# Handing out three parts of the attention factors with one bf16 product an edge tile, summed by VectorE

## The chip, the cores and the metric

One core of a Trainium2 chip runs the whole program. The metric is the device time of one execution in microseconds (us), the median of several runs. The engines are TensorE (PE; its weight loads are listed apart as PEld), VectorE (DVE), ScalarE (ACT), GpSimd (POOL), and SyncE (SP), which here only issues DMAs. Each engine runs its own instructions in order; semaphores tie them together.

## The reference, cut to what matters

The program is four layers on 12500 nodes with 256 features: graph attention with 8 heads over 212500 edges sorted by target node, a dense mixture of 8 experts, a mean over neighbours, and a routed mixture of experts. The change touches the attention, which the kernel computes in one stage with the dense mixture:

```python
h = einsum('ni,hio->hno', x, W)                       # x is normalised
attn_src = einsum('hno,ho->hn', h, a_src[..., 0])
attn_dst = einsum('hno,ho->hn', h, a_dst[..., 0])
edge_attn = leaky_relu(attn_src[:, src] + attn_dst[:, dst], 0.2)
e = exp(edge_attn - max(edge_attn))
out = segment_sum(e / (segment_sum(e, dst)[dst] + 1e-10) * h[:, src], dst) + x
```

With leaky_relu(a) = max(a, 0.2a), the exponential of an edge is the larger of two products, each of a factor of the source node with a factor of the target node. So a node carries 16 factors (8 heads, two slopes) for each side, and an edge's 8 weights come from 16 multiplications and 8 maxima.

## The kernel before, in words

The nodes are in 98 tiles of 128, the edges in tiles of 128 that follow the sorted targets. A node tile has 18 edge tiles in its normal window, which are worked on in four quarters of 5, 4, 5 and 4 edge tiles (`QUARTERS`). Earlier stages leave in HBM a table of source rows (256 values and 16 factors each) and in SBUF the target factors of all nodes, split into three bf16 parts whose sum is the fp32 value: `q3[node, tile, part, 16]`.

`attend_mix` is the fused stage. It has 49 groups of two node tiles. A group has 8 slots e = 0 to 7; slot e does one expert's part of the dense mixture for group q, and one quarter of the edges of the node tiles two groups on (`Slot(q, e)`: e = 0 and 4 start a tile, so slots 0, 2, 4, 6 have 5 edge tiles and 1, 3, 5, 7 have 4). Sixteen slots of edges run alone ahead of group 0, so the edges end with group 46, and 47 groups carry both. All orders are written out by hand.

For the edges of one slot:
- SP stages the edge lists (`stage`), POOL gathers the source rows into `m_ring` (`gather`), five or four indirect DMAs.
- DVE builds `ST` (`build_ST`, L1286), 128 x 128 of zeros and ones an edge tile in bf16, target nodes by edges, stored so that the columns of one edge tile lie 4 or 5 elements apart; and `S` (`build_S`, L1294), its transpose in fp32.
- PE hands the target factors out to the edges (`hand_out`, L1509): for each edge tile three products with the same `ST` as weights, 16 columns each, added up in PSUM (`psE`, two buffers). 15 or 12 weight loads and products a slot.
- DVE weighs (`weigh`): it multiplies `psE` with the gathered factors into `f` (L1310), takes the maximum of the two slopes (L1314), and scales the gathered rows with it into `V` (L1316).
- PE sums `S` times `V` into the node tile (`sum_up`, L1522).

For the dense mixture of a slot PE has three layers of 12 products in three passes of split fp32 (`layer1`, `layer2`, `layer3`, all L534), ACT the two ReLUs (`relu1`, L1632; `relu2`, L1643), and DVE the low halves of the split (`low_h1`: the cast L1329 and a difference, L522; `low_h2`: L522) and the weighted sum of the experts (`add`, L1423), which frees `psY` for the next `layer3`.

The orders in slot e of a group are
- PE: `layer1(e+1)`, `hand_out(e+1)`, `layer3(e-2)`, `layer2(e)`, `sum_up(e-1)`; in slot 0 `layer1(0)`, `turn_weights` (which needs the softmax weights from `softmax_end`, L1402), `hand_out(1)`, the previous group's `layer3(6)`, `sum_up(-1)`, `output_bias`, `layer1(1)`, `layer2(0)`.
- DVE: `low_h1(e)`, `build_ST(e+2)`, `low_h2(e-1)`, `weigh(e)`, `build_S(e+2)`, `add(e-2)`, and between them the softmax and normalisation of the next group (slots 1 to 7); in slot 0 `start_sum` (L1411) comes last.
- ACT: `relu1(e+1)`, `relu2(e)`.

`layer2(e)` waits for `low_h1(e)`, `layer3(e-2)` for `add(e-3)` and `low_h2(e-2)`, `hand_out(s)` for `ST(s)` and until the multiplication of slot s-2 has read `psE`.

Of the kernel before, what the change touches and what calls it, by code (L numbers as in the profile page):

```python
# [13 lines left out]
AX = mybir.AxisListType  # L14
ADD, SUB, MUL, MAX, MIN = ALU.add, ALU.subtract, ALU.mult, ALU.max, ALU.min
# [4 lines left out]
D = 256  # L20
KB = D // P
E = 212500
H = 8
# [31 lines left out]
TA = D + 2 * H  # L55
# [19 lines left out]
def build(nc, a, out, scratch):  # L75

    top = ExitStack()
    with top:
# [36 lines left out]
        with ExitStack() as first:  # L115
            k["W1"], k["W2"], k["Wo"] = (Split(sbuf, first, f"m{n}", [P, NX, KB, D]) for n in ("W1", "W2", "Wo"))
            k["Wr"] = sbuf(first, "mWr", [P, KB, NX])
            k["bo"] = sbuf(first, "mbo", [NX, D])
            k["br"] = sbuf(first, "mbr", [P, NX])
            k["bn_s"] = [sbuf(first, f"bn_s{i}", [P, NX * KB]) for i in range(2)]  # L120
            k["bn_b"] = [sbuf(first, f"bn_b{i}", [P, NX * KB]) for i in range(2)]
            k["q3"] = sbuf(first, "q3", [P, NT, 3, 2 * H], BF16)
            k["corr"] = sbuf(first, "corr", [P, NT, H])
            with ExitStack() as early:
                k["sd"] = sbuf(early, "sd", [P, NT, 2 * H])
                k["q"] = sbuf(early, "q", [P, NT + 1, 2 * H])
                k["amax"] = sbuf(early, "amax", [P, H])
                k["over_row"] = sbuf(early, "over_row", [1, P])
                phase(prepare, a, k, scratch)
                phase(project_attention, a, k, scratch)  # L130
                phase(bounds, a, k, scratch)
                phase(overflow, k, scratch)
            phase(attend_mix, a, k, scratch)
# [957 lines left out]
def at_least(eng, one, count):  # L1091

    if not (isinstance(count, int) and count <= 0):
        eng.wait_ge(one, count)


def attend_mix(nc, a, k, scratch, ctx, sem, sbuf, psum):
# [18 lines left out]
    ST = [sbuf(ctx, f"m_ST{i}", [P, P, QUARTERS[i]], BF16) for i in pair]  # L1116
    V = [sbuf(ctx, f"m_V{i}", [P, QUARTERS[i], NA]) for i in pair]
    f = sbuf(ctx, "m_f", [P, big, 2 * H])
# [23 lines left out]
    psE = [psum(ctx, f"m_psE{i}") for i in pair]  # L1142
    ps_acc = [psum(ctx, f"m_acc{i}") for i in pair]

    def s_(name):
        return sem(ctx, "m_" + name)
    const = s_("const")
    staged = [s_(f"staged{c}") for c in range(4)]
    gathered = [sem(ctx, f"m_gathered{c}", pool_dma=True) for c in range(4)]
    nodes_ok, S_ok, ST_ok, E_ok, f_ok, w_ok, V_ok, summed, U_ok = map(s_, (  # L1150
        "nodes_ok", "S_ok", "ST_ok", "E_ok", "f_ok", "w_ok", "V_ok", "summed", "U_ok"))
    g_in = [s_(f"g_in{i}") for i in pair]
    g_free, over_ok, den_ok, rec_ok, att_ok, x1_ok = map(s_, ("g_free", "over_ok", "den_ok", "rec_ok", "att_ok", "x1_ok"))
    st_ok, mv_ok, ve_ok, rs_ok, xl_ok = map(s_, ("st_ok", "mv_ok", "ve_ok", "rs_ok", "xl_ok"))
# [20 lines left out]
    with nc.Block() as block:  # L1175
# [92 lines left out]
        def _(v):  # L1268
# [31 lines left out]
            def weigh(s):  # L1300


                if not s.exists:
                    return
                size = s.size
                v.wait_ge(E_ok, s.a + 1)
                v.wait_ge(gathered[s.c], s.n * (16 * size) + 16 * size)
                e = psE[s.side][:, 0:size * 16].rearrange("p (t c) -> p t c", t=size)
                got = ring[:, s.first:s.first + size, :]
                nc.vector.tensor_tensor(f[:, 0:size, :], e, got[:, :, D:TA], MUL).then_inc(f_ok, 1)  # L1310
                v.wait_ge(f_ok, s.a + 1)
                at_least(v, summed, s.a - 1)
                to = V[s.side]
                nc.vector.tensor_tensor(to[:, 0:size, D:NA], f[:, 0:size, 0:H], f[:, 0:size, H:2 * H], MAX).then_inc(w_ok, 1)  # L1314
                v.wait_ge(w_ok, s.a + 1)
                nc.vector.tensor_tensor(  # L1316
                    to[:, 0:size, 0:D].rearrange("p t (h o) -> p t h o", h=H),
                    got[:, :, 0:D].rearrange("p t (h o) -> p t h o", h=H),
                    to[:, 0:size, D:NA].rearrange("p t (h x) -> p t h x", x=1).to_broadcast([P, size, H, HD]),
                    MUL).then_inc(V_ok, 1)  # L1320
# [115 lines left out]
            for q in starts:  # L1436
                for e in range(NX):
                    weigh(Slot(q, e))
                    if q.n == -1:
                        if e == 1:  # L1440
                            attended(g0)
                            front_start(g0, 1)
                        if e == 2:
                            front_end(g0, 1)
                        if e == 3:
                            low_XT(g0)
                            softmax_start(g0)
                        if e == 4:
                            softmax_end(g0)
                    build_ST(Slot(q, e + 2))  # L1450
                    build_S(Slot(q, e + 2))

            def body(q, before, after):

                for e in range(NX):
# [5 lines left out]
                    elif before:  # L1461
                        low_h2(q.prev(), NX - 1)
                    weigh(Slot(q, e))
                    if e:
                        build_S(Slot(q, e + 2))
# [34 lines left out]
        def _(pe):  # L1500
            def hand_out(s):

                if not s.exists:
                    return
                pe.wait_ge(ST_ok, s.a + 1)
                at_least(pe, f_ok, s.a - 1)
                for j in range(s.size):
                    for i in (2, 1, 0):
                        last_i = nc.tensor.matmul(psE[s.side][:, j * 16:j * 16 + 2 * H], ST[s.side][:, :, j],  # L1509
                                                  k["q3"][:, s.n, i, :], start=i == 2, stop=i == 0)  # L1510
                last_i.then_inc(E_ok, 1)

            def sum_up(s):
# [57 lines left out]
            def layer3(q, e):  # L1571
# [5 lines left out]
                last_i.then_inc(y_ps, 1)  # L1577

            hand_out(Slot(starts[0], 0))
            for q in starts:  # L1580
                for e in range(NX):
                    hand_out(Slot(q, e + 1))
                    if q.n == -1 and e == 3:
                        turn(g0, XL, 1, T_ok)
                        router(g0)
                    sum_up(Slot(q, e - 1))

            def body(q, before, after):
                pe.wait_ge(XT_low, q.n + 1)
                layer1(q, 0)  # L1590
                turn_weights(q)
                for e in range(NX):
                    if 0 < e < NX - 1:
                        layer1(q, e + 1)
                    hand_out(Slot(q, e + 1))
                    if e > 1:
                        layer3(q, e - 2)
                    elif before:
                        layer3(q.prev(), NX - 2 + e)
                    if e == 5 and after:  # L1600

                        pe.wait_ge(acc_ok, q.n + 1)
                        turn(q.next(), XL, q.n * 2 + 2, T_ok)
                    if e == 6 and after:
                        router(q.next())
                    if e == 0:
                        sum_up(Slot(q, -1))
                        output_bias(q)
                        layer1(q, 1)
                    layer2(q, e)  # L1610
                    if e:
                        sum_up(Slot(q, e - 1))
# [937 lines left out]
```

## Time and profile before

| | |
|---|---|
| time, median of 3 runs | 6364.5 us (6361.77 to 6368.09) |
| the profiled execution's own time | 6367.77 us |
| its span, from first to last instruction | 6365.9 us |
| PE busy in the span | 4966.5 us (78%) |
| DVE busy | 3976.5 us (62%) |
| POOL busy | 4158.5 us (65%) |
| ACT busy | 1755.5 us (28%) |
| granted TensorE clock, mean | 0.886 |

The fused stage runs from about 430 to 3300 us of the span. The page's forty slices are 159 us each, and the stage is slices 3 to 20; in these the digits for PE are 9 nearly throughout, those for DVE 8, for POOL 7. A busy PE is not yet PE at its peak, because products overlap; what counts is that the next product starts where the one before lets it. The list of waits tells which engine stands still for which.

### The profile page before, as it was taken

What the parts mean: (1) busy time and instruction counts of PE and PEld (TensorE: products, weight loads), DVE (VectorE), ACT (ScalarE), POOL (GpSimd) and SP (SyncE); (2) the same over time, 40 slices, a digit from 0 to 9 for tenths busy, and PEclk for the clock granted to TensorE, in tenths of its full rate; (3) what the DMA queues carried; (4) which work ended last, traced back from release to release, by engine and by line L of the source; (5) the groups of instructions that cost most, each with busy time, mean ns of one, the idle gap of its engine ahead of it and who ended that gap; (6) DMA issues with size and microseconds to landing.
All of it is one profiled execution on the core that took longest, in us unless ns stands there. A gap on an engine that the chain in (4) does not pass through costs nothing. (4 is left out here: it accounts for less than half of the span.)

```text
span 6365.9 us, 102080 instructions
## 1 busy us (share of the span) xinstructions
PE 4966.5 (78%) x33831; PEld 4443.7 (70%) x33832; DVE 3976.5 (62%) x9818; ACT 1755.5 (28%) x4052; POOL 4158.5 (65%) x4039
## 2 busy tenths in 40 slices
PE   4427999999999999999985666666666666665887
PEld 3326999999999999999984554454545544554887
DVE  6526898888888898888863333333333433334776
ACT  2202444444444444444440000000000000002554
POOL 1347777777777777777727777777777777771111
PEclk9658999999999999999997877787777777777999
DMA  6555555656555655666524444444444444443221
GB/s 189 154 153 148 164 164 160 163 163 167 158 161 166 165 164 160 163 164 165 159 76 129 127 136 128 127 128 134 126 123 122 126 120 118 119 120 106 69 79 50
DMA packets 639158, 877.60 MB, mean 138 GB/s; under 512 B 254782, under 2 KB 447376, under 8 KB 638050
## 3 DMA queue, kind: packets, MB, share of 16 engines
q0 software_dynamic: 183392, 501.66, 27.0%
q1 hardware_dynamic: 424972, 334.16, 19.4%
q10 hardware_dynamic: 30326, 35.87, 1.7%
q8 instruction: 253, 4.15, 0.3%
q14 instruction: 215, 1.76, 0.1%
HBM read 766.70 MB, written 155.49 MB: 145 GB/s over the span
## 5 line engine op out<-in xcount | busy, mean ns | idle before, releaser
L1241 POOL DMA_INDIRECT m_ring<-tab_a,m_src x1764 | 1994.1, 1130 | 675.1 <-issue 501.7
L1859 POOL DMA_INDIRECT eb_rows<-tab_b,eb_src x1764 | 1712.5, 971 | 541.1 <-issue 537.1
L2100 PE MATMUL eb_acc<-eb_rows,eb_S 128*128 128x257 f32 x3528 | 1133.2, 492 | 511.2 <-DMA eb_rows<-tab_b,eb_src 509.8
L2100 PEld LDWEIGHTS eb_acc<-eb_rows,eb_S 128*128 128x128 f32 x3528 | 886.4, 256 | 719.1 <-DMA eb_rows<-tab_b,eb_src 534.6
L1522 PE MATMUL m_acc<-m_V,m_S 128*128 128x264 f32 x3528 | 864.7, 391 | 0.0
L1926 DVE TENSOR_TENSOR eb_sum<-eb_acc,eb_sum 128x257 f32<-128x257 f32 x98 | 41.8, 426 | 1238.4 <-PE eb_acc L2100 1238.4
L1522 PEld LDWEIGHTS m_acc<-m_V,m_S 128*128 128x128 f32 x3528 | 648.9, 192 | 94.2
L1643 ACT ACTIVATE mh_high<-m_ps,bn_b,bn_s 128x256 fp32r<-128x256 f32 x784 | 441.3, 563 | 755.7 <-PE m_ps L534 752.5
L522 DVE TENSOR_TENSOR mh_low<-mh_full,mh_high 128x512 fp32r<-128x512 f32 x784 | 544.2, 694 | 109.5 <-ACT mh_full L1643 75.2
L1632 ACT ACTIVATE mh_full<-m_ps,bn_b,bn_s 128x256 f32<-128x256 f32 x784 | 400.5, 563 | 665.3 <-DVE mh_low L522 346.7
L1316 DVE TENSOR_TENSOR m_V<-m_ring,m_V 128x1280 f32<-128x1280 f32 (+1 forms) x392 | 532.8, 1359 | 13.4
L2178 ACT COPY rGT<-r_ps_g 128x512 f32<-128x512 f32 x98 | 52.6, 589 | 1577.3 <-PE r_ps_g L2110 1547.2
L1643 ACT ACTIVATE mh_full<-m_ps,bn_b,bn_s 128x256 f32<-128x256 f32 x784 | 441.2, 563 | 0.0
L2313 POOL DMA_INDIRECT out_dram<-xYR,xtok x76 | 74.8, 984 | 496.0 <-DVE xYR L2366 484.4
L1423 DVE SCALAR_TENSOR_TENSOR macc<-m_psY,mwg,macc 128x256 f32<-128x256 f32 x784 | 341.0, 476 | 62.3 <-PE m_psY L534 62.3
L534 PE MATMUL m_ps<-mXT_low,mW_high 128*128 128x256 f32 x1568 | 375.8, 321 | 0.0
L1908 DVE TENSOR_TENSOR eb_S<-eb_nodes,eb_dst 128x1152 f32<-128x1152 f32 x196 | 258.9, 1362 | 158.1 <-DMA eb_dst<-dst_p 156.4
L534 PE MATMUL m_psY<-mWo_low,mh_high 128*128 128x256 f32 x1568 | 344.1, 301 | 8.7 <-DVE macc L1423 8.7
L534 PE MATMUL m_ps<-mh_low,mW_high 128*128 128x256 f32 x1568 | 318.2, 284 | 2.4 <-ACT mh_full L1643 1.3
L534 PE MATMUL m_psY<-mWo_high,mh_low 128*128 128x256 f32 x1568 | 313.1, 280 | 0.0
L534 PE MATMUL m_ps<-mXT_high,mW_low 128*128 128x256 f32 x1568 | 312.5, 281 | 0.0
L534 PE MATMUL m_psY<-mWo_high,mh_high 128*128 128x256 f32 x1568 | 312.3, 280 | 0.0
(372 smaller groups left out, 10305.1 us busy)
## 6 DMA issues: line engine op xcount, KB each, us to landing
m_dstb<-dst_p SPq DMA_DIRECT2D x196, 320.0 KB
m_dstb<-dst_p SPq DMA_DIRECT2D x196, 256.0 KB
buf<-empty SPq DMA_DIRECT2D x49, 771.0 KB
m_ring<-tab_a,m_src POOLq DMA_INDIRECT x1764
eb_rows<-tab_b,eb_src POOLq DMA_INDIRECT x1764, 2.8
xw_stage<-in_L_ffn_w_dram ACTq DMA_DIRECT2D x16, 1024.0 KB, 8.2
over<-b_blank SPq DMA_DIRECT2D x9, 1452.0 KB, 15.3
mOV<-over SPq DMA_DIRECT2D x49, 264.0 KB, 4.8
```

The costliest lines, as they stand in the source:

```text
L522: return nc.vector.tensor_tensor(low, full, high.bitcast(FP32), SUB)
L534: last = nc.tensor.matmul(out, x[i], y[j], start=n == 0, stop=n == len(steps) - 1)
L1241: gp.indirect_dma_start(out=ring[:, j, :], out_offset=None, in_=scratch["tab_a"], in_offset=bass.IndirectOffsetOnAxis(ap=src[:, j:j + 1], ...
L1316: nc.vector.tensor_tensor(to[:, 0:size, 0:D].rearrange("p t (h o) -> p t h o", h=H), got[:, :, 0:D].rearrange("p t (h o) -> p t h o", h=H) ...
L1423: nc.vector.scalar_tensor_tensor(acc[p][:, j, :], psY[:, j * D:(j + 1) * D], wg[p][:, j, e:e + 1], acc[p][:, j, :], MUL, ADD).then_inc(y_o ...
L1522: last_i = nc.tensor.matmul(ps_acc[s.par][:, 0:NA], S[:, s.first + j, :], V[s.side][:, j, :], start=s.first + j == 0, stop=s.first + j == ...
L1632: ins = nc.scalar.activation(hf1[:, m, :], ps1[:, m * T2:(m + 1) * T2], ACT.Relu, bias=bn_b[0][:, c:c + 1], scale=bn_s[0][:, c:c + 1])
L1643: ins = nc.scalar.activation(part[:, m, :], ps2[:, m * T2:(m + 1) * T2], ACT.Relu, bias=bn_b[1][:, c:c + 1], scale=bn_s[1][:, c:c + 1])
L1859: gp.indirect_dma_start(out=rows_[q.par][j][:, t, 0:D], out_offset=None, in_=scratch["tab_b"], in_offset=bass.IndirectOffsetOnAxis(ap=src_ ...
L1908: return nc.vector.tensor_tensor(to, numbers[:, :].rearrange("p (x n) -> p x n", x=1).to_broadcast([P, n, P]), dst.rearrange("p (t y) -> p ...
L2100: last_i = nc.tensor.matmul(ps_acc[j][:, 0:NR], S[q.par][j][:, t, :], rows_[q.par][j][:, t, :], start=t == 0, stop=t == WT - 1)
L2313: gp.indirect_dma_start(out=out, out_offset=bass.IndirectOffsetOnAxis(ap=tok[:, j:j + 1], axis=0), in_=YR[:, j, :], in_offset=None, bounds ...
```

## The change

The three products of 16 columns an edge tile become one of 48, with the three parts side by side in PSUM instead of added there. VectorE first adds the three parts into `f` (a reduction whose inner step is 16 elements, 64 bytes, in PSUM), waits for itself on a new semaphore `e_ok`, and then multiplies `f` in place with the gathered factors. `psE` is free for the next but one `hand_out` after the reduction instead of after the multiplication.

```diff
-                e = psE[s.side][:, 0:size * 16].rearrange("p (t c) -> p t c", t=size)
                 got = ring[:, s.first:s.first + size, :]
-                nc.vector.tensor_tensor(f[:, 0:size, :], e, got[:, :, D:TA], MUL).then_inc(f_ok, 1)
+                nc.vector.tensor_reduce(f[:, 0:size, :], psE[s.side][:, 0:size * (6 * H)].rearrange("p (t i c) -> p t c i", t=size, i=3),
+                                        AX.X, ADD).then_inc(e_ok, 1)
+                v.wait_ge(e_ok, s.a + 1)
+                nc.vector.tensor_tensor(f[:, 0:size, :], f[:, 0:size, :], got[:, :, D:TA], MUL).then_inc(f_ok, 1)
                 v.wait_ge(f_ok, s.a + 1)
```

```diff
                 pe.wait_ge(ST_ok, s.a + 1)
-                at_least(pe, f_ok, s.a - 1)
+                at_least(pe, e_ok, s.a - 1)
                 for j in range(s.size):
-                    for i in (2, 1, 0):
-                        last_i = nc.tensor.matmul(psE[s.side][:, j * 16:j * 16 + 2 * H], ST[s.side][:, :, j],
-                                                  k["q3"][:, s.n, i, :], start=i == 2, stop=i == 0)
+                    last_i = nc.tensor.matmul(psE[s.side][:, j * (6 * H):(j + 1) * (6 * H)], ST[s.side][:, :, j],
+                                              k["q3"][:, s.n, :, :].rearrange("p i c -> p (i c)"), start=True, stop=True)
                 last_i.then_inc(E_ok, 1)
```

The rest of the diff declares the semaphore.

## Rows read from the trace of the kernel before

**Rows 1.** Busy us: stretch, length, PE, PEld, DVE, ACT, POOL; clock, DMA share, GB/s
```profile
545.00:3258.00 2713.00, 2705.38 (x22878) 2542.94 (x22876) 2398.51 (x5117) 1200.18 (x2547) 2029.54 (x1875) 1.00 0.59 161
```

**Rows 2.** Waits from 1000 to 3100 us: who for whom, total, times, longest
```profile
POOL m_ring L1241 <- DMA m_dstb<-dst_p: 128.8, 105, 3.0
DVE mh_high L1329 <- ACT mh_full L1632: 71.0, 37, 1.9
```

**Rows 3.** PE in order of time: start, length, line, out<-in, shape, count
```profile
1844.94 0.57 PE L1509 MATMUL m_psE<-q,m_ST 128*128 128x16 bf16 x12
1845.36 0.48 PE L534 MATMUL m_psY<-mWo_low,mh_high 128*128 128x256 f32 x2
...
1851.42 0.77 PE L1509 MATMUL m_psE<-q,m_ST 128*128 128x16 bf16 x15
1852.05 0.48 PE L534 MATMUL m_psY<-mWo_low,mh_high 128*128 128x256 f32 x2
1852.37 0.40 PE L534 MATMUL m_psY<-mWo_high,mh_low 128*128 128x256 f32 x2
1852.60 0.40 PE L534 MATMUL m_psY<-mWo_high,mh_high 128*128 128x256 f32 x2
...
1872.08 0.38 PE L1546 MATMUL m_psT<-ident,mwg 128*8 128x128 f32 x2
```

**Rows 4.** DVE by line and form, whole span: count, busy us, mean ns, idle before
```profile
L1310 DVE TENSOR_TENSOR m_f<-m_psE,m_ring 128x80 f32<-128x80 f32 x196 | 45.4, 232 | 35.7 <-DMA m_ring<-tab_a,m_src 35.7
L1310 DVE TENSOR_TENSOR m_f<-m_psE,m_ring 128x64 f32<-128x64 f32 x196 | 42.0, 214 | 8.8 <-DMA m_ring<-tab_a,m_src 8.8
```

**Rows 5.** The reductions, and a product read with a step, same view
```profile
L404 DVE TENSOR_REDUCE w_att<-w_tmp 128x8 f32<-128x256 f32 x4 | 1.7, 420 | 0.1
L802 DVE TENSOR_REDUCE b_one<-b_ps_u 1x1 f32<-1x128 f32 x2 | 0.6, 280 | 0.9 <-PE b_ps_u L896 0.9
L727 DVE TENSOR_REDUCE b_u<-b_bb 128x98 f32<-128x784 f32 x1 | 1.0, 970 | 0.0
L426 DVE TENSOR_REDUCE amax<-sd 128x8 f32<-128x784 f32 x1 | 1.5, 1460 | 13.7 <-ACT sd L480 13.7
L772 DVE TENSOR_TENSOR b_ST<-b_dst,b_node 128x384 f32<-128x384 int32 x24 | 20.5, 867 | 20.0 <-DMA b_dst<-dst_p 15.5 <-issue 2.2
```

**Rows 6.** DVE in order of time in the same group: start, length, idle before
```profile
1820.00 0.69 DVE L1411 TENSOR_TENSOR macc<-mR,m_psT 128x512 f32<-128x512 f32 x1 [0.23 <-PE m_psT L1552]
...
1824.90 0.70 DVE L522 TENSOR_TENSOR mh_low<-mh_full,mh_high 128x512 fp32r<-128x512 f32 x1 [0.75 <-ACT mh_full L1643]
...
1832.02 0.23 DVE L1310 TENSOR_TENSOR m_f<-m_psE,m_ring 128x80 f32<-128x80 f32 x1
1832.29 0.20 DVE L1314 TENSOR_TENSOR m_V<-m_f 128x40 f32<-128x40 f32 x1
...
1850.39 0.87 DVE L1423 SCALAR_TENSOR_TENSOR macc<-m_psY,mwg,macc 128x256 f32<-128x256 f32 x2
...
1865.36 0.69 DVE L522 TENSOR_TENSOR mh_low<-mh_full,mh_high 128x512 fp32r<-128x512 f32 x1 [0.35 <-ACT mh_full L1643]
...
1869.37 0.17 DVE L1402 TENSOR_TENSOR mwg<-mlg,mls 128x16 f32<-128x16 f32 x1
...
1877.29 0.69 DVE L1411 TENSOR_TENSOR macc<-mR,m_psT 128x512 f32<-128x512 f32 x1 [0.23 <-PE m_psT L1552]
```

**Rows 7.** A wait of PE for DVE in the first group, in order of time
```profile
588.64 0.80 PE L534 MATMUL m_psY<-mWo_low,mh_high 128*128 128x256 f32 x2 [6.49 <-DVE macc L1423]
589.23 0.63 PE L534 MATMUL m_psY<-mWo_high,mh_low 128*128 128x256 f32 x2
589.66 0.63 PE L534 MATMUL m_psY<-mWo_high,mh_high 128*128 128x256 f32 x2
...
587.71 0.87 DVE L1423 SCALAR_TENSOR_TENSOR macc<-m_psY,mwg,macc 128x256 f32<-128x256 f32 x2
```

More of the change, by code:

```diff
@@ L1149, in attend_mix @@
     gathered = [sem(ctx, f"m_gathered{c}", pool_dma=True) for c in range(4)]
-    nodes_ok, S_ok, ST_ok, E_ok, f_ok, w_ok, V_ok, summed, U_ok = map(s_, (
-        "nodes_ok", "S_ok", "ST_ok", "E_ok", "f_ok", "w_ok", "V_ok", "summed", "U_ok"))
+    nodes_ok, S_ok, ST_ok, E_ok, e_ok, f_ok, w_ok, V_ok, summed, U_ok = map(s_, (
+        "nodes_ok", "S_ok", "ST_ok", "E_ok", "e_ok", "f_ok", "w_ok", "V_ok", "summed", "U_ok"))
     g_in = [s_(f"g_in{i}") for i in pair]
```

## The prediction

> **What bounds the kernel now.** I read the busy times of the fused stage first, then the waits, then one group in order of time. From 545 to 3258 us PE is busy 2705.38 of 2713 us at the full clock, DVE 2398.51 and POOL 2029.54 [rows 1]. In the list of waits no row names PE as the waiting engine above a few tenths a group; ACT, POOL and DVE wait [rows 2]. So PE sets the pace, and time taken off PE is time won, as long as nothing that PE waits for comes late. A group lasts from one `start_sum` to the next: 1877.29 - 1820.00 = 57.29 us [rows 6]. DVE has 2398.51 / 2713 = 88% of that, 50.6 us, so only 6.6 us a group are free there, in places that matter below. POOL's busy share is 75%, but issuing between its gathers isn't counted as busy; what shows its room is its wait for staged lists, 128.8 us in the 36.6 groups of 2100 us, 3.5 us a group [rows 2]. Three engines within a few us of each other: a gain of 5% on one is not simply a gain.
>
> **What the change takes off PE.** `hand_out` of a 4-tile slot takes 1845.36 - 1844.94 = 0.42 us for 12 products, one of a 5-tile slot 1852.05 - 1851.42 = 0.63 us for 15 [rows 3]: 0.035 and 0.042 us for a weight load with its product. Four and five remain. At the same price each they take 0.14 and 0.21 us; this saves 0.28 and 0.42 us a slot, 4 x 0.70 = 2.80 us a group. The products grow from 16 to 48 columns. The dense layers pass two products of 256 columns every 0.23 us (1852.37 to 1852.60 [rows 3]), so 0.46 ns a column; 32 more columns are at most 0.015 us a product if nothing of them lies beside the next weight load, and then the savings are 0.22 and 0.345 us. I take the first, since a product of 256 columns in 0.117 us hides its own load entirely. If PE stayed the pace, 47 groups x 2.80 = 132 us would be won.
>
> **What it puts on DVE.** One reduction a slot, 240 elements in and 80 out (5 tiles) or 192 and 64. Reductions of neighbouring elements took 280 ns for 128 elements from PSUM and 420 for 256 [rows 5], so 1.09 ns an element: 402 and 350 ns. The new one reads with a step of 64 bytes, from PSUM. No row has both. With a step of 64 bytes, from SBUF, a reduction of 784 elements took 1460 ns, against 970 for the same number side by side [rows 5]: 0.625 ns more an element, +150 and +120. L772 reads with a step of 72 bytes and took 867 ns for 384 elements; side by side these would be 280 + 256 x 1.09 = 560, so +0.80 ns an element, +192 and +154 [rows 5]. Below the price of neighbouring elements I see nothing that would bring it. I take the price of L426, the row that shares operation, type and step; the ends are the price without the step and that of L772. Behind the reduction DVE waits for its own semaphore: from L1310's end to L1314, which waits in the same way, 0.04 us pass (1832.25 to 1832.29 [rows 6]). The multiplication stays what it is (232 and 214 ns [rows 4]), but for reading SBUF instead of PSUM. So a slot of DVE grows by w5 = 0.59 and w4 = 0.51 us, 4.4 us a group; without a price on the step by 0.44 and 0.39, by L772's by 0.63 and 0.54. Queued behind this wait are the rest of `weigh`, `build_S`, `add` and the whole order of DVE; `sum_up`, `layer3` and `layer2` wait for these. Freeing `psE` one operation earlier gives nothing: `hand_out` doesn't wait now. SP and POOL get no instruction; the lists of slot s are staged after an earlier `weigh`, so POOL follows DVE, with 3.5 us to spare.
>
> The Trainium skill speaks against the change here: "Advanced Engine Details and Errata", section Memory Cachelines, gives PSUM lines of 8 bytes, SBUF lines of 16, and wants at least two hits on a line. L426 and L772 bear it out for SBUF; for PSUM no run here shows it, and by it the step would cost what I take or more.
>
> **Where it lands.** The question is how late DVE comes to what PE waits for. DVE is back in step with PE once a group, in slot 1: `low_h1(1)` waits 71.0 / 37 = 1.92 us for ACT [rows 2], and `low_h2(0)` 0.75 us for `relu2(0)` at 1824.90 [rows 6], both set by PE's products just before. From there DVE runs with no real pause until 1865.36 [rows 6]. Two of its results on the way are wanted early:
> - Chain A, to `layer3(3)` in slot 5, which starts at 1852.05 [rows 3] and needs `add(2)`, done at 1850.39 + 0.87 = 1851.26 [rows 6]. Room 0.79 us, less 0.06 that a waiting PE needs after DVE's end (588.58 to 588.64 [rows 7]): 0.73. On the chain lie `weigh` of slots 1 to 4, 2 x 0.51 + 2 x 0.59 = 2.19 us more. So this part of the group becomes 2.19 - 0.73 = 1.46 us longer than it is, whatever PE saves inside it. Outside it PE still saves the `hand_out` of slots 6, 7 and 0: 0.28 + 0.42 + 0.28 = 0.98. Sum: +0.48 us a group.
> - Chain B, to `turn_weights` at the start of the next group, 1872.08 [rows 3], which needs the softmax weights, done at 1869.37 + 0.17 = 1869.54 [rows 6]. Room 2.54 - 0.06 = 2.48, and the pause of 0.35 us before 1865.36 [rows 6] is eaten first. On it lie `weigh` of slots 1 to 7, 4 x 0.51 + 3 x 0.59 = 3.81 us. Outside it PE saves slot 0 alone, 0.28. Sum: 3.81 - 0.35 - 2.48 - 0.28 = +0.70 us a group.
>
> The later of the two sets the group: 57.29 + 0.70 = 57.99 us. PE then waits 2.80 + 0.70 = 3.5 us a group, in a few pieces of about 1 us. All that DVE does later is covered by its pauses in slots 0 and 1. 47 groups have edges beside the dense mixture: 47 x 0.70 = +33 us. The 16 slots ahead of group 0 have DVE waiting for gathers (35.7 us before the 5-tile multiplications in the span [rows 4]); there the reductions are hidden, and if they weren't, 16 x 0.55 = 9 us would be the cost. The rest of the program is untouched. The profiled execution took 6367.77 us (span 6365.9, 1.9 us around it), 3.3 above the median of 6364.5; the sum is 6367.8 + 33 = 6401 against it, and **6397 us** against the median.
>
> **The rivals.**
> - *No price on the step in PSUM: no change.* Chain A: 2 x 0.39 + 2 x 0.44 = 1.66 - 0.73 - 0.98 = -0.05 us; chain B: 2.88 - 0.35 - 2.48 - 0.28 = -0.23. A decides, -2 us in all: 6362. With the dearer products (0.22 + 0.345 + 0.22 saved outside the chain) A is +0.14 and the time 6371. It decides from the point where the reduction of 240 elements takes under some 0.43 us. For it: PE puts 256 fp32 columns into PSUM in 0.117 us [rows 3], so PSUM is no slow memory in itself. Against it: both rows with such a step are dear, and the operation is the same.
> - *The step as dear as L772's:* w 0.63 and 0.54; chain B 4.05 - 3.11 = +0.94, +44 us: 6409.
> - *DVE's additions hidden, PE stays the pace: faster.* All of the 132 us would give 6232. It would need room of more than 1.66 + 1.82 us at chain A, where 0.73 is. A milder form, the reduction at half the price of a neighbouring one (w about 0.25), gives A 1.00 - 1.71 = -0.71, hence -33 us: 6331. No row shows a reduction that cheap.
> - *The clock.* After a wait of 6.49 us PE's pairs came every 0.43 us in place of 0.23 [rows 7], the lower of its two levels. If waits of about 1 us did that for 3 us in each group, 47 x 1.5 = 70 us more: 6467. Against it: the stage has clock 1.00 throughout [rows 1], and PE would still be busy for 94%.
> - *The change not doing what it says* (products of 48 columns that take as long as three of 16): DVE's chains stay, and the savings outside them go: A +1.46, +69 us, 6433. Against it: 0.46 ns a column.
>
> **How the numbers follow.** The dear step, L426's price up to L772's: 0.48, forecast 6397, from 6386 to 6409. No price on the step: 0.36, from 6354 to 6378. PE the pace in full or in part: 0.11, below 6352. Clock or dear products: 0.05, above 6430. The range 6355 to 6412 leaves out some 0.18. About 0.2% (12.7 us) is what a measurement of this kernel can tell from no change. Faster: 0.11 and 0.02 of the second case, 0.13. Slower: 0.48 less 0.01 of milder effect, and 0.05, 0.52. Same: the other 0.34 of the second case and that 0.01, 0.35. The forecast's own range is 6386 to 6409.
>
> **What would show it.** The reduction's row at about 550 and 470 ns (400 and 350 for the first rival); L1509 four or five times a slot and 0.14 to 0.28 us; PE idle of some 3 us a group before `layer3`, `layer2` and `turn_weights`, released by DVE's L1423, L522 and L1402, where there is none now; DVE busy above 93% of the stage; the group from 57.3 to about 58 us; POOL waiting a little longer for the lists. A group under 57 us, or PE still without waits, would make the chains wrong; a reduction of 400 ns and a group of 58 would mean a wait that I haven't seen.

## The result, and the profile after

The kernel after takes 6385.1 us (median of 10 runs, 6381.2 to 6394.2), the kernel before, run beside it, 6367.9 (10 runs): a ratio of 1.0028, 95% interval 1.0020 to 1.0037, 17 us slower. Forecast were 33 us, in a range that holds the measured time. The direction and the engine that decides were right, the direction with luck: the price that was to make the kernel slower isn't there, and a wait that I hadn't seen, with some smaller terms, made it slower in its place.

The stretch that [rows 1] shows of before, with the same columns:

```profile
545.00:3258.00 2713.00, 2600.64 (x19405) 2416.87 (x19403) 2523.64 (x5483) 1197.34 (x2534) 1990.52 (x1876) 1.00 0.61 161
```

In this stretch PE is busy for 105 us less and DVE for 125 more; DVE is at 93%, PE at 96% in place of 99.7%. The waits of 1000 to 3100 us (who for whom, total, times, longest), beside [rows 2]:

```profile
POOL m_ring L1241 <- DMA m_dstb<-dst_p: 179.4, 99, 4.4
PE m_ps L534 <- DVE mh_low L522: 56.8, 72, 1.4
PE m_psY L534 <- DVE macc L1425: 22.8, 46, 0.8
DVE mXM L1352 <- POOL mrs L1248: 6.8, 10, 1.2
```

PE waits for DVE now, 79.6 us in the 36.5 groups of this stretch, 2.2 us a group. Where: PE in order of time (start, length, line, shape, count, idle before it) in slots 3 to 5 of the group that [rows 3] shows:

```profile
1846.09 0.38 PE L1510 MATMUL m_psE<-q,m_ST 128*128 128x48 bf16 x5
1846.31 0.48 PE L534 MATMUL m_psY<-mWo_low,mh_high 128*128 128x256 f32 x2
...
1849.06 0.47 PE L534 MATMUL m_ps<-mh_low,mW_high 128*128 128x256 f32 x2 [1.08 <-DVE mh_low L522]
...
1854.16 0.31 PE L1510 MATMUL m_psE<-q,m_ST 128*128 128x48 bf16 x4
1854.32 0.48 PE L534 MATMUL m_psY<-mWo_low,mh_high 128*128 128x256 f32 x2
...
1861.97 0.51 PE L534 MATMUL m_psY<-mWo_low,mh_high 128*128 128x256 f32 x2 [0.54 <-DVE macc L1425]
```

`hand_out` takes 0.22 us for five products and 0.16 for four (start to the start of `layer3`), where [rows 3] had 0.63 and 0.42. PE gives it back in its waits before `layer2(3)` and `layer3(3)`. The new and the changed instructions of DVE, by line and form (count, busy us, mean ns, idle before):

```profile
L1309 DVE TENSOR_REDUCE m_f<-m_psE 128x80 f32<-128x240 f32 x188 | 74.8, 398 | 1.4 <-DMA m_ring<-tab_a,m_src 1.4
L1309 DVE TENSOR_REDUCE m_f<-m_psE 128x64 f32<-128x192 f32 x189 | 65.8, 348 | 4.7 <-DMA m_ring<-tab_a,m_src 4.7
L1312 DVE TENSOR_TENSOR m_f<-m_f,m_ring 128x80 f32<-128x80 f32 x188 | 45.6, 243 | 6.5
L1312 DVE TENSOR_TENSOR m_f<-m_f,m_ring 128x64 f32<-128x64 f32 x189 | 42.8, 226 | 6.5
```

The reduction costs 398 and 348 ns: what neighbouring elements cost, no more. I had taken 550 and 470.

For the time of a group I read an instruction that comes once in each of the 49 groups, the reciprocal of the softmax (count, duration, first and last start). Of before:

```profile
L1400 DVE RECIPROCAL mls<-mls x49: 165/166/167, 530.5 to 3286.0; 128x2 f32<-128x2 f32 x49
```

Of after:

```profile
L1402 DVE RECIPROCAL mls<-mls x49: 166/166/167, 533.0 to 3300.6; 128x2 f32<-128x2 f32 x49
```

From first to last: 2755.5 us before, 2767.6 after, 12.1 us more in 48 groups, 0.25 us each; another 2.5 us are lost ahead of the first, and 3.5 behind the last (3079.9 us to the end of the span before, 3083.4 after; in the first four experiments it was 3074.0 to 3087.7). But the groups aren't alike. By the starts of `start_sum`, of 44 groups (the third to the 46th) 12 take 58.0 to 58.7 us and the others 57.1 to 57.8; before all took 57.3 or 57.4. In the long ones DVE waits for POOL ahead of `back_end` (the row of mXM above). A group of 57.5 and one of 58.0 us, DVE and POOL in order of time:

```profile
1598.50 0.68 DVE L1413 TENSOR_TENSOR macc<-mR,m_psT 128x512 f32<-128x512 f32 x1
...
1610.15 0.42 POOL L1246 TENSOR_SCALAR mve<-mmv 128x2 f32<-128x2 f32 x1
1610.66 0.72 POOL L1248 TENSOR_TENSOR mrs<-mve,mhalf 128x2 f32<-128x2 f32 x1
1611.36 1.49 DVE L1318 TENSOR_TENSOR m_V<-m_ring,m_V 128x1280 f32<-128x1280 f32 x1
...
1656.00 0.67 DVE L1413 TENSOR_TENSOR macc<-mR,m_psT 128x512 f32<-128x512 f32 x1
...
1668.73 1.49 DVE L1318 TENSOR_TENSOR m_V<-m_ring,m_V 128x1280 f32<-128x1280 f32 x1
1668.78 1.52 POOL L1246 TENSOR_SCALAR mve<-mmv 128x2 f32<-128x2 f32 x1
1670.14 0.82 DVE L1294 TENSOR_TENSOR m_S<-m_nodes,m_dst 128x640 f32<-128x640 f32 x1
1670.38 1.16 POOL L1248 TENSOR_TENSOR mrs<-mve,mhalf 128x2 f32<-128x2 f32 x1
1671.58 0.74 DVE L1352 TENSOR_SCALAR mXM<-macc,mmv,mrs 128x256 f32<-128x256 f32 x2 [0.62 <-POOL mrs L1248]
...
1714.00 0.68 DVE L1413 TENSOR_TENSOR macc<-mR,m_psT 128x512 f32<-128x512 f32 x1
```

In the first, POOL's normalisation begins 11.65 us after `start_sum` and is done when `weigh`'s large multiplication (L1318) begins. In the second it begins 12.78 us after it, beside that multiplication, and its two instructions take 2.68 us in place of 1.14. In the kernel before it ended, as a mean of 35 groups, 2.75 us ahead of `back_end`. From 1000 to 3100 us nine of the ten long groups are of this kind: the first of the two instructions began inside L1318 and took 0.98 to 1.54 us, where it took 0.24 to 0.44 us in all 63 other cases. In the tenth it began only 15.18 us after `start_sum`.

### The profile page after: what moved, and what is told of

Read it like the earlier page. It is cut to its first block and busy times, and to the rows that moved or that the text cites. A ratio compares the mean times of both kernels' runs of the same rounds, so it can differ in the third digit from the quotient of the medians.

```text
span 6384.0 us, 95417 instructions
## 1 busy us (share of the span) xinstructions
PE 4887.3 (77%) x30303; PEld 4337.1 (68%) x30304; DVE 4112.6 (64%) x10210; ACT 1760.1 (28%) x4052; POOL 4116.0 (64%) x4039
## 5 line engine op out<-in xcount | busy, mean ns | idle before, releaser
L1241 POOL DMA_INDIRECT m_ring<-tab_a,m_src x1764 | 1947.2, 1104 | 728.5 <-issue 496.6
L522 DVE TENSOR_TENSOR mh_low<-mh_full,mh_high 128x512 fp32r<-128x512 f32 x784 | 541.7, 691 | 65.4 <-ACT mh_full L1644 52.0
L1318 DVE TENSOR_TENSOR m_V<-m_ring,m_V 128x1280 f32<-128x1280 f32 (+1 forms) x392 | 533.1, 1360 | 13.4
```

The source lines that it names most:

```text
L522: return nc.vector.tensor_tensor(low, full, high.bitcast(FP32), SUB)
L1241: gp.indirect_dma_start(out=ring[:, j, :], out_offset=None, in_=scratch["tab_a"], in_offset=bass.IndirectOffsetOnAxis(ap=src[:, j:j + 1], ...
L1318: nc.vector.tensor_tensor(to[:, 0:size, 0:D].rearrange("p t (h o) -> p t h o", h=H), got[:, :, 0:D].rearrange("p t (h o) -> p t h o", h=H) ...
```

## The experiments

The theory at first: DVE's chain A sets the group; its additions have the contiguous price, which alone gives 6362 to 6371 (the first rival of the prediction); and the late normalisation on POOL does the rest. The rivals: PE still sets the pace; or DVE's free 6.6 us hide what it got; or the long groups have another cause.

### Each half of the change alone

Without the reduction:

```diff
-                nc.vector.tensor_reduce(f[:, 0:size, :], psE[s.side][:, 0:size * (6 * H)].rearrange("p (t i c) -> p t c i", t=size, i=3),
-                                        AX.X, ADD).then_inc(e_ok, 1)
-                v.wait_ge(e_ok, s.a + 1)
-                nc.vector.tensor_tensor(f[:, 0:size, :], f[:, 0:size, :], got[:, :, D:TA], MUL).then_inc(f_ok, 1)
+                e = psE[s.side][:, 0:size * (6 * H)].rearrange("p (t c) -> p t c", t=size)
+                nc.vector.tensor_tensor(f[:, 0:size, :], e[:, :, 0:2 * H], got[:, :, D:TA], MUL).then_inc(f_ok, 1)
```

PE's wait for `e_ok` goes back to `f_ok` with it.

> The kernel after with its product of 48 columns, but without the reduction: VectorE multiplies the first of the three parts straight from PSUM. Left out is the sum of the other two parts, so the factors are less exact. PE saves as in the kernel after, DVE works as before. If chain A (DVE from slot 1 to add(2), for layer3 of slot 5) sets the group as soon as PE gets faster: of the 1.82 us that PE saves inside the chain only the room of 0.73 us counts, with the 0.98 us outside it 1.71 us a group, 47 groups, about -80 us: 6290. If PE stays the pace in spite of DVE: 2.8 us a group, -130 us: 6240. If the product of 48 columns were as dear as three of 16: no change, 6368.

6326.5 us, 0.9930 of before (0.9915 to 0.9945), -40 us: half of what chain A gives and a third of what PE saves. The waits tell where the other half went:

```profile
PE m_psY L534 <- DVE macc L1423: 20.4, 26, 0.8
DVE mXL L1350 <- POOL mrs L1248: 16.2, 26, 0.6
```

In 26 of 37 groups DVE waits 0.62 us for POOL's second normalisation, ahead of `front_end` in slot 4, which lies on chain A ahead of `add(2)`; and in 26 PE then waits for `add(2)`. By the starts of `start_sum` a group without that wait takes 55.7 to 55.8 us, as chain A says (57.3 - 1.71 = 55.6), one with it 56.4. PE isn't the pace here, and a wait for POOL lies on the chain.

Without the saving on PE:

```diff
-                    last_i = nc.tensor.matmul(psE[s.side][:, j * (6 * H):(j + 1) * (6 * H)], ST[s.side][:, :, j],
-                                              k["q3"][:, s.n, :, :].rearrange("p i c -> p (i c)"), start=True, stop=True)
+                    for i in (2, 1, 0):
+                        at = j * (6 * H) + i * (2 * H)
+                        last_i = nc.tensor.matmul(psE[s.side][:, at:at + 2 * H], ST[s.side][:, :, j],
+                                                  k["q3"][:, s.n, i, :], start=True, stop=True)
```

> The kernel after, but with three products of 16 columns an edge tile, each put beside the others in PSUM: the result is the same, PE does as many products as before, DVE does the reduction. If chain A sets the group, its four slots of reduction and wait (about 0.39 and 0.44 us) less the room of 0.73 us make a group 0.9 to 1.0 us longer, +45 us: 6413. If the 6.6 us a group in which DVE was free hide it: no change, 6368. If only the late normalisation on GpSimd (L1248) made the kernel after slower: about +12 us as there, 6380 to 6385.

6415.8 us, 1.0076 (1.0061 to 1.0092), +49 us. Its once-a-group row:

```profile
L1402 DVE RECIPROCAL mls<-mls x49: 165/166/167, 531.2 to 3333.7; 128x2 f32<-128x2 f32 x49
```

2802.5 us, 0.98 us a group more than before; chain A gives 0.93, and 0.05 more for the multiplication (L1312 is 11 and 12 ns longer than L1310 in [rows 4]). POOL is not late in it: its first normalisation ends 2.9 us ahead of `back_end`, and DVE waits twice for the second in the whole stretch. The list of waits shows little of what PE loses (4.9 us before `layer2` and 1.5 before `layer3` in 2100), and PE counts as busy for 2086.67 of the 2100 us; the starts of its steps show the loss. As means of 35 groups they are 0.21 us further apart than before from `layer3(1)` to `layer2(3)`, 0.32 from `layer3(2)` to `layer2(4)`, 0.30 from `hand_out(6)` to `layer3(3)`, 0.10 and 0.08 inside `layer2(3)` and `layer2(4)`, and nowhere else by more than 0.02. All of the loss lies between slot 3 and `layer3(3)`. So chain A, with the room of 0.73 us and the contiguous price, is shown by this run.

### The price of a step

Twelve reductions at the start of the program, with sums of 3 (240 and 480 elements) and of 32 (512 elements), stepped by 64 bytes (L246, L249) and side by side (L248, L250), from SBUF (`tile_no`) and PSUM (`ps_p`):

```diff
+                    step(nc.vector.tensor_reduce(to, x[:, 0:w].rearrange("p (t i c) -> p t c i", i=3, c=16), AX.X, ADD))
...
+                    step(nc.vector.tensor_reduce(to, x[:, 0:w].rearrange("p (c i) -> p c i", i=3), AX.X, ADD))
...
+                step(nc.vector.tensor_reduce(v1[:, 0:16], x[:, 0:512].rearrange("p (t c) -> p c t", c=16), AX.X, ADD))
+                step(nc.vector.tensor_reduce(v2[:, 0:16], x[:, 0:512].rearrange("p (c t) -> p c t", c=16), AX.X, ADD))
```

> The kernel after with twelve more reductions at the start of the program, of 240, 480 and 512 elements, side by side and with a step of 64 bytes, from SBUF and from PSUM. If the step costs in PSUM what it costs in SBUF, as forecast: 400 ns side by side and 550 with the step for 240 elements in both, 650 and 950 for 480. If PSUM has no price on the step, as the kernel after suggests: 400 and 400 from PSUM, 400 and 550 from SBUF. If the price of the other line came from something else than its step (its length of 16 sums of 49): no difference in either for the sums of three.

DVE in order of time (start, length, line, out<-in, shapes):

```profile
2.21 0.42 DVE L246 TENSOR_REDUCE v<-tile_no 128x80 f32<-128x240 f32 x1
2.67 0.40 DVE L248 TENSOR_REDUCE v<-tile_no 128x80 f32<-128x240 f32 x1
...
4.52 1.00 DVE L249 TENSOR_REDUCE v<-tile_no 128x16 f32<-128x512 f32 x1
5.56 0.69 DVE L250 TENSOR_REDUCE v<-tile_no 128x16 f32<-128x512 f32 x1
6.28 0.41 DVE L246 TENSOR_REDUCE v<-ps_p 128x80 f32<-128x240 f32 x1
6.72 0.41 DVE L248 TENSOR_REDUCE v<-ps_p 128x80 f32<-128x240 f32 x1
...
8.55 0.69 DVE L249 TENSOR_REDUCE v<-ps_p 128x16 f32<-128x512 f32 x1
9.27 0.69 DVE L250 TENSOR_REDUCE v<-ps_p 128x16 f32<-128x512 f32 x1
```

None of the expectations held as a whole (and L426 makes 8 maxima of 98, not 16 sums of 49 as I wrote there). The step costs 0.31 us in 512 elements (0.61 ns each, near the 0.625 of L426 in [rows 5]) only from SBUF and only in the long sums; in sums of 3 it costs 0.02 us in 240 elements and 0.04 in 480 even from SBUF, and from PSUM nothing in any of the three. Each form was measured once. There are two differences to the row I took the price from, the memory and the length of a sum, and each takes away nearly all of it.

### The normalisation on POOL

First I moved the wait on DVE: `back_end` a slot later.

```diff
-                    if e == 2 and before:
+                    if e == 3 and before:
                         back_end(q.prev(), q.n * 2 + 1)
```

> The kernel after with one edit: VectorE's back_end (mXM, L1352) is queued a slot later, in slot 3, so that it needn't wait for GpSimd's normalisation L1248. If that wait makes the long groups (58.2 us in a quarter of them against 57.3): these go, all groups have about 57.3 us, some -12 us against the kernel after: 6370 to 6375. If the long groups have another cause, of which the wait is only a sign: 6385 as the kernel after.

6400.1 us, 1.0052 (1.0038 to 1.0066): slower than the kernel after, which no theory had said. The wait had moved, not gone: `back_end` now stands ahead of `front_start` in slot 3, so the second normalisation begins later, and DVE waits for it in slot 4:

```profile
DVE mXL L1352 <- POOL mrs L1248: 23.2, 27, 1.2
PE m_psY L534 <- DVE macc L1425: 43.5, 36, 1.9
```

This run doesn't tell the theories apart. The next one leaves DVE's order alone and moves both normalisations on POOL between the second and the third gather of the same slot (measured from `start_sum` they begin 2.2 and 1.8 us earlier, as means of 36 groups); the same edit on the kernel before is its control.

```diff
                 for j in range(s.first, s.first + s.size):
+                    if between and j == s.first + 2:
+                        norm(*between)
                     gp.indirect_dma_start(...)
```

> The kernel after, with GpSimd's two normalisations a group between the second and the third gather of the slot in which they stood behind the last: about 2.5 us earlier, and VectorE's order as it was. If the wait of VectorE for them makes the long groups (58.2 us, a quarter of them): all groups take 57.3 us, 12 us less than the kernel after: 6370 to 6375. If the long groups have another cause: 6385.

> The earlier normalisations alone, on the kernel before. If TensorE sets that kernel's pace, so that VectorE's waits and delays there are hidden: no change, 6368 to 6372, and then 6361 of the earlier normalisations on the kernel after is a gain of the pair. If the late normalisation costs the kernel before as much as the kernel after: some 24 us less, 6345.

On the kernel after: 6360.8 us, 0.9981 of before (0.9972 to 0.9990). On the kernel before: 6362.0, 0.9996 (0.9987 to 1.0005), no change. So the earlier place is worth 0.0047 of 6367, 30 us (24 by the medians), on the kernel after, and nothing that can be told on the kernel before. The waits of DVE for POOL are gone from the first; what is left of PE's, and its once-a-group row:

```profile
PE m_ps L534 <- DVE mh_low L522: 45.0, 65, 1.2
PE m_psY L534 <- DVE macc L1430: 16.8, 37, 0.6
```

```profile
L1407 DVE RECIPROCAL mls<-mls x49: 165/166/167, 531.5 to 3271.2; 128x2 f32<-128x2 f32 x49
```

2739.7 us against 2767.6 after: 0.58 us a group, more than twice what the long groups had let me expect (12 x 0.9 / 44 = 0.25). The rest lies in groups that didn't wait; 35 of them take 57.06 us as a mean now, 57.60 in the kernel after. As a mean of 35 groups, DVE's stretch from `low_h2(0)` to the end of `add(2)` is 0.55 us shorter: 0.2 of it is the wait for POOL, 0.2 the copy L1331 of slot 4, which took 0.59 us in the kernel after and 0.39 here, and 0.13 are L522 and L1286 behind that copy.

But the change hadn't made these three longer. In slot 4 of the kernel before they take as long as in the kernel after (0.58, 0.74 and 0.61 us as means, and 0.59, 0.74 and 0.61), and in the run with DVE's half alone too. The copy of one group, with POOL's gather beside it, of before:

```profile
1844.07 0.95 POOL L1241 DMA_INDIRECT m_ring<-tab_a,m_src  x1 [0.30 <-issue]
1844.67 0.60 DVE L1329 CAST mh_high<-mh_full 128x512 fp32r<-128x512 f32 x1
```

Of after:

```profile
1623.34 0.95 POOL L1241 DMA_INDIRECT m_ring<-tab_a,m_src  x1 [0.30 <-issue]
1623.94 0.59 DVE L1331 CAST mh_high<-mh_full 128x512 fp32r<-128x512 f32 x1
```

And with the earlier normalisations on the kernel after:

```profile
1837.33 0.40 DVE L1336 CAST mh_high<-mh_full 128x512 fp32r<-128x512 f32 x1
```

The copy is long when a gather of POOL ends 0.26 to 0.40 us behind its start, and then it ends 0.24 to 0.26 us behind the gather. Of 2047 such copies, between 1000 and 3100 us of seven of these kernels, all 200 of this kind took 0.52 to 0.65 us, and none of the others more than 0.51. With the earlier normalisation POOL is in the normalisation's first instruction at that point, in all 36 groups from 1000 to 3100 us.

So of the 0.55 us a group (26 us in 47 groups) only 0.2 (9 us) is what the change cost by being late for `back_end`. The other 0.35 (some 16 us) is a price that the kernel before pays as well. There PE sets the pace and hides it, and so the control can't show it: in it the same stretch of DVE gets shorter too, from 26.45 to 26.27 us, and the time stays.

### DVE's order, and DVE's load

In each slot `add(e-2)` and `low_h1(e+1)` ahead of `weigh(e)` and `build_S(e+2)` (the main part of the edit):

```diff
+                    if e > 1:
+                        add(q, e - 2)
+                        if e < NX - 1:
+                            low_h1(q, e + 1)
+                        elif after:
+                            softmax_end(q.next())
                     weigh(Slot(q, e))
...
-                    if e > 1:
-                        add(q, e - 2)
```

> The kernel after with another order on VectorE: in each slot add of two slots before, low_h1 of the next slot and softmax_end stand ahead of weigh and build_S of this slot, in place of behind them. The work is the same. If chain A sets the group, add(2) no longer has weigh(4) and build_S(4) ahead of it, some 2.4 us of new room: then PE's saving counts until DVE's sum of work (some 55.5 us a group) or the next chain sets the end, down to -1.7 us a group, -80 us: 6290 to 6320. If VectorE's order doesn't matter, because its sum of work or GpSimd's gathers set the pace: 6385 as the kernel after.

6387.7 us, 1.0032 (1.0019 to 1.0046): nothing won. What the new order pushed back is late instead:

```profile
PE m_psT L1537 <- DVE mXL L1352: 58.1, 36, 2.3
PE m_psE L1515 <- DVE m_f L1309: 35.3, 62, 1.2
DVE mXM L1352 <- POOL mrs L1248: 16.8, 26, 1.2
```

PE waits 1.6 us a group for `front_end`'s result and 1.0 for the reduction of two slots before, which frees `psE`; none of that was there. The run doesn't decide on chain A; it shows that this order has no room either. Other orders were not tried.

So I took work off it. ScalarE, busy for 44% of the stage, writes the rounded half of h1 itself:

```diff
-                nc.vector.tensor_copy(h1[e % 2].high[:, :, :], hf1[:, :, :]).then_inc(h1_high, 1)
...
-                    ins = nc.scalar.activation(hf1[:, m, :], ps1[:, m * T2:(m + 1) * T2], ACT.Relu, ...)
+                    for part in (h1[e % 2].high, hf1):
+                        ins = nc.scalar.activation(part[:, m, :], ps1[:, m * T2:(m + 1) * T2], ACT.Relu, ...)
```

> The kernel after, but ScalarE writes the rounded half of h1 itself in relu1, as relu2 does for h2, and VectorE's copy L1331 (0.41 us and 0.04 us of waiting, eight times a group) falls away: 1.8 us off chain A, about as much as its four reductions put on. The result is the same. If chain A is what kept PE's saving from counting: of 1.82 us inside the chain 0.73 + 0.14 now count, with 0.98 outside 1.85 us a group, 47 groups, -87 us: 6280. If GpSimd's normalisation stops it as in the kernel without the reduction (groups of 56.4 us): -43 us, 6325. If relu1's longer work on ScalarE (1.1 in place of 0.55 us a tile) is late for layer2: 6385 or more.

> The same edit on the kernel before, where VectorE is 3.6 us a group freer by it. If PE sets that kernel's pace: no change, 6360 to 6370. If VectorE's chain already sets it: 6280 to 6300. If relu1's longer work is late for layer2: some 10 to 50 us more.

> Both edits on the kernel after: the rounded half of h1 on ScalarE, and the two normalisations earlier on GpSimd. If chain A and the late normalisation are all that stands against PE's saving: 1.85 us a group, 6280, and no group waits for GpSimd. If GpSimd's whole work (36 gathers of 1.25 us and more, and two normalisations) is the pace at 56.4 us a group: 6325 as without the earlier normalisation.

On the kernel after 6377.8 us, 1.0006 (0.9997 to 1.0015); with the earlier normalisations too 6325.2, 0.9924 (0.9909 to 0.9939); on the kernel before 6417.9, 1.0071 (1.0056 to 1.0086). So by the ratios DVE's load off chain A is worth 14 us alone (1.0028 to 1.0006), and 36 with the earlier normalisations (0.9981 to 0.9924), both less a wait that the edit adds (below). In the first of them DVE waits for POOL in nearly every group:

```profile
DVE mXL L1350 <- POOL mrs L1248: 21.2, 34, 0.6
DVE mXM L1350 <- POOL mrs L1248: 11.2, 18, 0.6
```

That the kernel before loses 45 us, though its DVE has 3.6 us a group less to do, fits a kernel whose pace PE sets, for the edit puts a wait on PE; it is the same in all three (here of the kernel before):

```profile
PE m_ps L534 <- ACT mh_full L1631: 23.3, 36, 0.7
```

0.65 us of the 0.74 by which its groups got longer: a `layer1` waits for the longer `relu1`. I took it for that of slot 0 first.

```diff
-                    for part in (h1[e % 2].high, hf1):
+                    for part in ((h1[e % 2].high, hf1) if e else (hf1,)):
```

> As the kernel with both edits (rounded half of h1 on ScalarE, normalisations earlier on GpSimd), but relu1 of the first slot of a group and VectorE's copy there stay as in the kernel after. If the 0.65 us a group in which TensorE's layer1(1) waited for the longer relu1(0) were on the path: 56.17 - 0.65 = 55.5 us a group, -31 us: 6295. If GpSimd's gathers, which now hardly ever wait for a list, are the pace at 56.2 us a group: 6325 as with both edits.

6314.9 us, 0.9919 (0.9904 to 0.9934), the same as without; the wait is still there, 24.8 us in 38 times. I had mistaken the slot: it stands before `layer1(2)`, in slot 1, right behind `layer1(1)` and `layer2(0)`, and needs `relu1(1)`. So with `e != 1` in place of `e`:

> As the kernel with both edits (rounded half of h1 on ScalarE, normalisations earlier on GpSimd), but relu1 of the second slot of a group, in place of the first, stays as in the kernel after: the wait of 0.65 us a group stands before layer1(2), which needs relu1(1). If that wait is on the path: 56.15 - 0.65 = 55.5 us a group, -31 us against the kernels with both edits (0.992 of the kernel before): 0.987, 6285 to 6295. If GpSimd's gathers are the pace at 56.2 us a group: the wait goes and the time stays, 0.992, 6315 to 6325.

6296.2 us, 0.9886 (0.9870 to 0.9903): faster than both kernels, 70 us less than the one before.

```profile
PE m_psY L534 <- DVE macc L1433: 17.2, 38, 0.5
DVE m_f L1314 <- DMA m_ring<-tab_a,m_src: 8.0, 12, 1.3
```

```profile
L1410 DVE RECIPROCAL mls<-mls x49: 165/166/167, 533.1 to 3209.4; 128x2 f32<-128x2 f32 x49
```

2676.3 us, 1.65 us a group less than before, of the 2.80 that PE saves. The wait for `relu1` is gone, 0.45 us a group for `add(2)` is left, and DVE begins to wait for gathers. No wait of POOL for a list is left in this kernel. That alone doesn't make POOL the next bound: none is left with the earlier normalisations on the kernel before either, and here POOL still waits for DVE's mean and variance (`mmv`) ahead of the normalisation, 27.2 us in 38 times. What bounds this kernel is open.

## Why the prediction came out as it did

- **PE's saving: right.** 0.41 and 0.26 us a slot measured, 0.42 and 0.28 forecast. A product of 48 columns takes 0.040 to 0.044 us with its load, one of 16 took 0.035 to 0.042: the columns cost next to nothing, and the dearer product is out.
- **PE no longer the pace; chain A: right.** [rows 6] and [rows 3] gave 1852.05 - 1824.90 = 27.15 us from `low_h2(0)` to `layer3(3)`; as a mean of 35 groups it is 27.18 before, 28.37 after, 28.18 with DVE's half alone. PE's waits are in front of `layer2` and `layer3`, 2.2 us a group by the list and 2.9 by the starts (`hand_out` gives 2.66 us and the group is 0.27 longer); forecast were 3.5. Outside the chain PE saves 0.91 us a group (30.15 to 29.24), 0.98 forecast.
- **The price of the step: wrong, and this is the term that made +33 of the sum's -2.** I took 150 and 120 ns for a step of 64 bytes from L426 in [rows 5]. Measured: 0. That row shares operation, type and step, but reads SBUF and reduces 98 elements to one where the new one reads PSUM and sums 3; I had weighed the memory as a rival and not seen the length at all. The Trainium skill, "Advanced Engine Details and Errata", section Memory Cachelines, on which I leaned beside it, gives PSUM lines of 8 bytes and wants every two consecutive elements contiguous; its word of slowing down is on matmuls. The runs here show no such price for VectorE reading PSUM at 64 bytes (0.41 us either way), so there the measurement decides.
- **Chain B: fell with it.** Without the step's price it asks for -0.23 us, and no wait of PE stands before `turn_weights`.
- **POOL "with 3.5 us to spare": the step that was missing.** I read POOL's room from its wait for lists and left it there; the two normalisations in POOL's order, for which DVE waits on chain A itself, had a room of 2.75 us (the first) and 1.7 us (the second, as a mean). The wait for the first costs 6.8 us in the 36.5 groups, 0.19 a group, 9 us in all. That the normalisation begins later once `weigh` is longer and the lists are staged later (POOL's wait for them rose from 128.8 to 179.4 us) fits; why it begins later still in one group of four, and so falls into L1318, stays open. The earlier place brings back more than this wait, as shown above, so its 24 to 30 us are not the size of this term.
- So the sum with what was measured is: -2 us of the first rival, 9 for POOL, 2 for the multiplication (0.05 us a group), 3 for the saving outside the chain, which is 0.07 smaller; some 12 us, where the groups from 1000 to 3100 us got longer by 0.27 us each (57.33 to 57.60), 13 in 47. The rest of the 17 lies ahead of the first group and behind the last, and of it no run shows the cause. The forecast of "slower" was right on a sum with 35 us too much for the step and some 14 too little for the three others, which it had at nothing or too low. The kernel with DVE's half alone, in which POOL isn't late, came out at +49 us for 45 expected; the sum without the step's price would have said no change.
- **The clock: right.** 1.00 in the stage in spite of PE's waits.

## What to carry to other kernels

Work moved from the engine that sets the pace to one that is 88% busy is won only where that engine's results aren't awaited: look for the place where the two are in step, and count the room from there to each result, for this engine and for whatever small job on a third engine it waits for. A price read from one row holds for its memory, its step and its length together; a run with twelve short instructions would have told them apart. And a wait that is moved to another slot has to be followed to what stands behind it there, as two of these experiments show. What an edit wins back isn't the cost of what the change did: a control on a kernel that another engine paces hides a gain on the chain, and only the chain's instructions, one by one, tell the two apart.

## What the runs showed of the hardware

- Of the reductions of fp32 on VectorE that were measured here, once each, only the one from SBUF in long sums paid for a step of 64 bytes: 512 elements in sums of 32 took 1.00 us against 0.69; in sums of 3, 240 elements took 0.42 against 0.40; from PSUM 0.69 and 0.41 either way.
- GpSimd's work gets longer when it begins beside some of VectorE's. Of the 1314 gathers between 1000 and 3100 us of the kernel after, the 228 that began inside L1318 took 1.61 us as a median; the 192 in which L1318 began took 0.95, as did the 780 away from it and from L1294. The first instruction of the normalisation took 0.98 to 1.54 us when it began inside L1318 and 0.24 to 0.44 otherwise. The Trainium skill, "GPSIMD Engine Reference", section Specifications, says that GpSimd shares its SBUF interface with VectorE, with contention where an instruction of VectorE has two SBUF inputs; L1318 and L1294 have two, and these rows agree.
- VectorE's work gets longer beside GpSimd's, too: the copy of 128x512 fp32 to fp32r took 0.52 to 0.65 us in the 200 cases in which a gather ended 0.26 to 0.40 us behind its start, and at most 0.51 in 1847 others. What of the gather holds it up no run shows.
